# The front of an attention and expert kernel, reordered, with the third weight bound taken from TensorE products

### Which function is being tuned?

```python
x = x + xattn(layernorm(x), ctx_512, ctx_512, Wq, bq, Wk, bk, Wv, bv, Wo, bo)   # x (8, 256, 128), ctx (8, 64, 64), 16 heads of 8
x = x + ffn(layernorm(x), Wg, Wu, Wd)                                           # Wg, Wu (8, 128, 512), Wd (8, 512, 128)

def xattn(q, k, v, ...):          # q @ Wq + bq, k @ Wk + bk, v @ Wv + bv, split in 16 heads
    attn = softmax(qh @ kh.T / sqrt(8))
    return concat(attn @ vh) @ Wo + bo

def ffn(x, Wg, Wu, Wd):           # all 8 experts, summed
    for wg, wu, wd in zip(Wg, Wu, Wd):
        acc = acc + (silu(x @ wg) * (x @ wu)) @ wd
    return acc
```

### Which lines change?

All of it is in the front and the first steps. The down weights' bound comes from Gram products like the other two (32 more products of 128 columns), and the four passes of squares on ScalarE, with the VectorE steps behind them, go. The softmax sums of batches 0 and 1 are formed in a bank of their own ahead of the values, the output bias is added by a product with a row of ones, the query and key work of the second chunk moves behind the first step, the second chunk's row statistics move behind batch 0's second norm, and loads, memsets and Gram products stand in another order. The second chunk's normed rows are still written by ScalarE (`second_rows`).

```diff
             sp.dma_start(x_by_b[:, 1:2], x_view[:, 1:2]).then_inc(s_x[1], 16)
-            weights(0)
-            weights(2)
+            weights(0, (2, 0, 1))
+            weights(2, (2, 0, 1))
             rows(1)
             sp.dma_start(wo_sb[:, :], Wo).then_inc(s_wo, 16)
             sp.dma_start(bo_sb[:, :], bo.partition_broadcast(P)).then_inc(s_bo, 16)
             for e in range(4, E, 2):
-                weights(e)
+                weights(e, (0, 1))
+            for e in range(4, E, 2):
+                weights(e, (2,))
...
             pool.wait_ge(s_cst, 2)
             pool.memset(k_rows[96:P, :, :, :].bitcast(F32), 1.0).then_inc(s_krow, 1)
-            pool.memset(k_rows16[96:P, :, :, :], A_TOP).then_inc(s_krow, 1)
+            pool.wait_ge(s_krow, 1)
+            pool.memset(v32[:, :, :, :], 0.0).then_inc(s_vz, 1)
+            pool.memset(nmax_parts[:, :, :, :], 0.0).then_inc(s_np, 1)
+            pool.memset(v_ones_all2[:, :], 0.0).then_inc(s_vone, 1)
+            for j in range(2):
+                for a in range(2):
+                    pool.wait_ge(s_vone, 2 * j + a + 1)
...
 
-            def clear():
-                pool.memset(v32[:, :, :, :], 0.0).then_inc(s_vz, 1)
+            def first_norm_rows(b):
+                pool.wait_ge(s_rstd, b + 1)
+                for t in range(T * b, T * b + T):
+                    pool.tensor_scalar(xn[:, t, :], x_sb[:, t, :], mv[:, t, 0:1], rstd[:, t:t + 1], ALU.subtract, ALU.mult).then_inc(s_xn, 1)
...
-            def down_squares(n, scratch):
-                act.wait_ge(s_w[n][2], 16)
-                nc.scalar.activation(scratch, w32[:, 2, 2 * n:2 * n + 2, :], ACT.Square, accum_out=wsq[:, n:n + 1]).then_inc(s_wsq, 1)
 
...
             first_rows_T(1)
             for j in range(2):
                 first_values_copy(j)
-            down_squares(0, prob[:, 0:2, :])
+            act.wait_ge(s_ctx, 16)
+            squares(0, ctx_sb.rearrange("p n d -> p (n d)"), P, gated[1][:, 0:KT_TILES * DC])
+            act.wait_ge(s_wk, 32)
+            squares(1, wk_sb[:, :], DC + 1, gated[0][0:DC + 1, 0:D])
+            nc.scalar.activation(sums[:, 4:5], bq_sb[:, :], ACT.Square).then_inc(s_sq, 1)
             for r in range(R):
                 first_query_high(1, r)
             for r in range(R):
                 shift_rows(0, r, MT0_BANK)
             for r in range(R):
                 exps(0, r, SH0_BANK[0][r])
-            down_squares(1, prob2[:, 0:2, :])
             for r in range(R):
                 shift_rows(1, r, MT0_BANK)
             for r in range(R):
                 exps(1, r, SH0_BANK[1][r])
             act.wait_ge(s_table, 1)
             nc.scalar.activation(silu_c[:, :], half_c[:, :], ACT.Silu).then_inc(s_table, 1)
+            rows2(0)
             for t in range(4):
                 second_rows(t)
-            rows2(0)
-            act.wait_ge(s_o_ps, 1)
-            down_squares(2, prob[:, 0:2, :])
-            rows_T(1)
-            down_squares(3, prob[:, 2:4, :])
-            act.wait_ge(s_scaled, 3)
-            query_high(1)
             rows_high(0)
             act.wait_ge(s_ws, 1)
             weight_high(0, 0)
+            rows_T(1)
             rows_high(1)
             weight_high(1, 0)
...
-                    if i == 1:
-                        act.wait_ge(s_ws, 2)
-                        weight_high(2, 0)
-                    if i == 2:
+                    if i == 3:
                         values_copy(2 * CB, B, 2)
-                    if i == 3:
+                    if i == 5:
...
@@ -753,6 +751,16 @@
                 dve.wait_ge(s_nmh, b + 1)
                 nc.vector.tensor_tensor(lo, nmax[:, :, :, :], nmax_parts[:, :, :, 0:J], ALU.subtract).then_inc(s_nml, 1)
 
+            def first_sums_inverse(b):
+                dve.wait_ge(s_os_ps, b + 1)
+                dve.wait_ge(s_wo_ps, b)
+                nc.vector.reciprocal(r_sum[:, :], ps[:, ONES0_BANK, 0:LQ]).then_inc(s_rs, 1)
+
+            def first_norm_out(b):
+                dve.wait_ge(s_o_ps, b + 1)
+                dve.wait_ge(s_rs, b + 1)
+                nc.vector.tensor_tensor(oT[:, :], ps[:, O_BANK[b], 0:LQ], r_sum[:, :], ALU.mult).then_inc(s_o, 1)
+
             def norm_out(b):
...
-            bounds_squared()
             row_max(1, 0, 2, S0_BANK[1][0])
             row_max(1, 2, 4, S0_BANK[1][2])
             max_parts(1)
+            first_sums_inverse(0)
+            first_norm_out(0)
+            bounds_squared()
             bounds()
-            norm_stats(4, 8, s_x[2])
-            norm_out(0)
             residual(0)
             norm2(0)
+            norm_stats(4, 8, s_x[2])
 
...
-            def gate_up_factors():
+                nc.vector.tensor_scalar(wnormd[:, 0:3], ident[0:3, 0:3], wnormd[:, 3:4], None, ALU.mult).then_inc(s_wd, 1)
+
+            def weight_scales():
+
                 dve.wait_ge(s_wb_ps, 1)
-                nc.vector.tensor_scalar(wnorm[:, 0:2], ps[:, GRAM_BANK, 0:2], 1e-24, 1e24, ALU.max, ALU.min).then_inc(s_wm1, 1)
-                scale_steps(0, 2, 2)
+                nc.vector.tensor_scalar(wnorm[:, :], ps[:, GRAM_BANK, 0:3], 1e-24, 1e24, ALU.max, ALU.min).then_inc(s_wm1, 1)
+                dve.wait_ge(s_wm1, 2)
+                nc.vector.tensor_scalar(wexp[:, :].bitcast(I32), wnorm[:, :].bitcast(I32), 24, 23, ALU.logical_shift_right, ALU.logical_shift_left).then_inc(s_wm1, 1)
+                dve.wait_ge(s_wm1, 3)
+                nc.vector.tensor_scalar(wexp[:, :], wexp[:, :], 2.0 ** 65, None, ALU.mult).then_inc(s_wm1, 1)
+                dve.wait_ge(s_wm1, 4)
+                nc.vector.reciprocal(fac[:, 4:7], wexp[:, :]).then_inc(s_wm1, 1)
...
 
-            norm_out(1)
-            weight_norms()
+            first_sums_inverse(1)
+            first_norm_out(1)
             residual(1)
             norm2(1)
+            weight_norms()
             weight_norms_all()
-            gate_up_factors()
+            weight_scales()
+            second_rows2()
             rows_low(0)
-            second_rows2()
             weight_low(0, 0)
             rows_low(1)
             weight_low(1, 0)
-            query_low(1)
-            key_parts(0)
...
                         y_add(c - 1)
+                    if i == 0:
+                        query_low(1)
+                        key_parts(0)
                     if i == 1:
-                        down_factors()
                         weight_low(2, 0)
-                    if i in (6, 8):
-                        key_parts(i // 2 - 2)
+                        factors()
...
                 mm.then_inc(s_st_ps, 1)
+
+            def first_sums(b):
+                pe.wait_ge(s_p, n_exp(b, R - 1))
+                pe.wait_ge(s_rs, b)
+                for a in range(2):
+                    for r in range(R):
+                        mm = nc.tensor.matmul(ps[32 * r:32 * r + 32, ONES0_BANK, 0:LQ], v_ones_all2[:, 16 * a:16 * a + 32], prob_of(b)[:, r, LQ * a:LQ * a + LQ],
+                                              start=(a == 0), stop=(a == 1))
+                mm.then_inc(s_os_ps, 1)
+
+            def first_values(b):
+                for a in range(2):
+                    for r in range(R):
+                        mm = nc.tensor.matmul(ps[32 * r:32 * r + 32, O_BANK[b], 0:LQ], v32[:, b, r, 16 * a:16 * a + 32], prob_of(b)[:, r, LQ * a:LQ * a + LQ],
+                                              start=(a == 0), stop=(a == 1))
+                mm.then_inc(s_o_ps, 1)
 
             def values(b):
                 pe.wait_ge(s_p, n_exp(b, R - 1))
@@ -1055,7 +1073,9 @@
             def project(b):
                 pe.wait_ge(s_o, b + 1)
                 for t in range(T):
-                    mm = nc.tensor.matmul(ps[:, O_BANK[b], D * t:D * t + D], oT[:, P * t:P * t + P], wo_sb[:, :], start=True, stop=True)
+                    mm = nc.tensor.matmul(ps[:, O_BANK[b], D * t:D * t + D], oT[:, P * t:P * t + P], wo_sb[:, :], start=True, stop=b >= CB)
+                    if b < CB:
+                        mm = nc.tensor.matmul(ps[:, O_BANK[b], D * t:D * t + D], ones_all[0:1, :], bo_sb[0:1, :], start=False, stop=True)
                 mm.then_inc(s_wo_ps, 1)
 
...
                     w = w_top[:, m, 2 * (F * 2 * n + P * k) + 1:2 * (F * 2 * n + P * k) + 2 * P:2]
-                    mm = nc.tensor.matmul(ps[:, GRAM_BANK, P * m:P * m + P], w, w, start=(n == 0 and m == 0 and k == 0), stop=(n == E // 2 - 1 and m == 1 and k == 2 * FT - 1))
-                if n == E // 2 - 1 and m == 1:
+                    mm = nc.tensor.matmul(ps[:, GRAM_BANK, P * m:P * m + P], w, w, start=(n == 0 and m == 0 and k == 0), stop=(n == E // 2 - 1 and m == 2 and k == 2 * FT - 1))
+                if n == E // 2 - 1 and m == 2:
                     mm.then_inc(s_gr_ps, 1)
...
                     pe.wait_ge(s_vsb, 2)
                 first_queries(1, r)
             pe.wait_ge(s_nm, 2)
+            weight_gram(0, 0)
             maxima_T(0, MT0_BANK)
+            weight_gram(0, 1)
```

(178 more changed lines are left out.)

51 lines of the change are left out of this document (24 added, 27 removed).

### What did one profiled run look like?

The page is one execution under the profiler, slowest core; times in us unless marked ns, Lnnn a source line. Parts: engine busy times, 40 slices in busy tenths (PEclk is TensorE's granted clock), DMA queues, the critical chain, the costliest instruction groups (busy, mean ns, idle before and its releaser), DMA issues.

```text
span 338.0 us, 5459 instructions
## 1 busy us (share of the span) xinstructions
PE 321.6 (95%) x1838; PEld 167.0 (49%) x1838; DVE 225.8 (67%) x402; ACT 238.6 (71%) x439; POOL 194.3 (57%) x219
## 2 busy tenths in 40 slices
PE   7899779998999999999999999999999999999995
PEld 7677434444454345554544444454545444444464
DVE  6977898978877656666859678877664443343334
ACT  4878586699867766697855766787865765665664
POOL 6251387564754774776456764554565765556563
PEclk9979999999999999999999999999999999999999
DMA  3993100000001000000001000000000000000000
GB/s 107 351 354 110 40 8 2 0 0 2 2 11 30 19 2 8 23 3 0 2 13 44 4 3 31 0 3 0 2 1 3 0 0 31 2 0 0 4 0 31
DMA packets 14880, 10.51 MB, mean 31 GB/s; under 512 B 3842, under 2 KB 12804, under 8 KB 14852
## 3 DMA queue, kind: packets, MB, share of 16 engines
q1 hardware_dynamic: 14194, 10.13, 10.0%
q10 hardware_dynamic: 658, 0.04, 0.1%
HBM read 7.74 MB, written 1.05 MB: 26 GB/s over the span
## 4 chain that ended last, share of the span: by engine, by line
PE 70%; DVE 11%; ACT 8%; issue 6%; POOL 4%; POOLq 0%; DVEq 0%; ACTq 0%
PE ps L1175 19%; PE ps L1172 19%; PE ps L1169 19%; PE ps L1051 3%; PE ps L1042 2%; POOL hl L427 2%; ACT hh L613 2%; PE ps L1028 2%; DVE nmax L742 2%; DVE h L903 2%; DVE w L785 2%; PE ps L982 1%; DVE r_sum L758 1%; ACT w L550 1%; POOL rstd L365 1%
## 5 line engine op out<-in xcount | busy, mean ns | idle before, releaser
L427 POOL TENSOR_TENSOR hl<-h,hh 128x512 f16<-128x512 f32 (+1 forms) x131 | 149.3, 1143 | 112.3 <-ACT hh L613 112.1
L903 DVE SCALAR_TENSOR_TENSOR h<-ps,fac,sg 128x512 f32<-128x512 f32 (+1 forms) x81 | 58.4, 722 | 62.4 <-ACT sg L604 61.6
L1172 PE MATMUL ps<-xh,w 128*128 128x512 f16 (+1 forms) x264 | 98.4, 373 | 1.3 <-DVE w L785 1.2
L1169 PE MATMUL ps<-xh,w 128*128 128x512 f16 (+1 forms) x264 | 98.4, 373 | 0.9 <-ACT xh L547 0.5
L1175 PE MATMUL ps<-xl,w 128*128 128x512 f16 (+1 forms) x264 | 98.4, 373 | 0.0
L604 ACT ACTIVATE sg<-ps,fac 128x512 f32<-128x512 f32 (+1 forms) x81 | 53.8, 664 | 44.6 <-PE ps L1175 44.5
L613 ACT CAST hh<-h 128x512 f16<-128x512 f32 (+1 forms) x132 | 79.0, 598 | 4.3 <-DVE h L903 2.8
L1175 PE MATMUL ps<-hl,w 128*128 128x512 f16 (+1 forms) x132 | 49.2, 373 | 1.7 <-POOL hl L427 1.7
L906 DVE SCALAR_TENSOR_TENSOR gated<-sg,ps 128x512 f32<-128x512 f32 x51 | 34.9, 684 | 22.1 <-ACT sg L606 21.6
L1172 PE MATMUL ps<-hh,w 128*128 128x512 f16 (+1 forms) x132 | 49.1, 372 | 0.3 <-DVE w L785 0.3
L1169 PE MATMUL ps<-hh,w 128*128 128x512 f16 (+1 forms) x132 | 49.2, 373 | 0.1
(11 more groups left out here) (164 smaller groups left out, 321.1 us busy)
## 6 DMA issues: line engine op xcount, KB each, us to landing
w<-in_L_ffn_Wg SPq DMA_DIRECT2D x4, 512.0 KB, 7.9
w<-in_L_ffn_Wu SPq DMA_DIRECT2D x4, 512.0 KB, 8.5
w<-in_L_ffn_Wd SPq DMA_DIRECT2D x4, 512.0 KB, 9.2
x_sb<-in_x SPq DMA_DIRECT2D x3, 256.0 KB, 9.2
q_op<-q_hi SPq DMA_DIRECT2D x24, 32.0 KB, 1.9
out_rows<-y_sb SPq DMA_DIRECT2D x3, 256.0 KB, 2.1
q_op<-q_lo SPq DMA_DIRECT2D x12, 32.0 KB, 1.9
k_op<-k_rows SPq DMA_DIRECT2D x24, 8.0 KB
```

Of the source, the lines that this page charges most:

```text
L427: pool.tensor_tensor(hl[i % 4][:, cols], h32[:, i % 4, cols], hh[i % 4][:, cols], ALU.subtract).then_inc(s_hl, 1)
L903: nc.vector.scalar_tensor_tensor(out=h32[:, i % 4, cols], in0=ps[:, 2 + u % 2, cols], scalar=fac[:, 1:2], in1=sg[i % 2][:, cols], op0=ALU. ...
L1169: nc.tensor.matmul(dst, w16[:, m, e, cols], hi, start=start, stop=False)
L1172: nc.tensor.matmul(dst, w16[:, 3 + m, e, cols], hi, start=False, stop=False)
```

### What were the times without the change?

| what | value |
|---|---|
| time, median of 3 | 339.11 us (338.88 to 339.21) |
| profiled execution, its own time and its span | 339.85 us, 338.0 us |
| PE (TensorE) busy | 321.6 us, 95% |
| ACT (ScalarE) busy | 238.6 us, 71% |
| DVE (VectorE) busy | 225.8 us, 67% |
| POOL (GpSimd) busy | 194.3 us, 57% |
| DMA | 10.51 MB, most of it in the first 30 us |

### Faster or slower?

Change in run time: +3.4%.

| | before | with the change |
|---|---|---|
| time, median | 339.0 us (338.87 to 339.21, 4 runs) | 350.64 us (348.94 to 351.64, 4 runs) |
| ratio | | 1.0338, interval 1.0296 to 1.0379 |
| profiled execution, its own time and its span | 339.85 us, 338.0 us | 350.83 us, 348.9 us |
| PE busy | 321.6 us, 95% | 328.8 us, 94% |
| ACT busy | 238.6 us | 234.8 us |

What follows compares the result with a forecast made beforehand. With PE nearly full from about 50 us, the change could act only on the first step's start and the thin stretch behind it. 339.1 + 1.3 (later first step) - 0.5 (behind it) = 339.9 us, range 337.4 to 341.4.

Steps and rivals of the forecast that it cites:

- the end of the second batch's exponentials: Softmax of batch 1 before the first step: the last exponentials were put about 1 us earlier.
- the 40 Gram products: On PE behind the second projection: 2.4 us, where 32 (2.01 us) ran under the second reciprocal before.
- 0.5 us back: Stretch behind the first step: DVE loses about six small down-scale steps (1.1 us), keeps three; queries and keys move within it.
- the reciprocal: Second reciprocal on DVE: held by row statistics and scales' arithmetic, it moves up only about 0.6 us, to 28.0.
- the chain to the scales: From the Gram diagonal to the scales: about 3.5 us alone instead of 4.55, scales near 37.0 instead of 35.3.
- the start of the Gram products: On PE before the first step: the 40 products follow the second projection and end near 33.4 instead of 30.5.
- The first step, forecast for 38.5 us: After scales, two norm rows, transpose and copy: first step near 38.5, 1.3 us later than at 37.2.
- the forecast for the whole: Whole kernel: 339.1 + 1.3 - 0.5 = 339.9 us, range 337.4 to 341.4.
- The gains that the forecast counted: Before the first step: about 0.9 us of products hide under the 1.76 us reciprocal; first exponentials start some 0.7 us sooner.

### Why was the prediction wrong?

It said 339.9 us, a range of 337.4 to 341.4, slower with a chance of 0.49. The kernel takes 350.64: the side was right, the size was not, and the range missed by 9 us.

**The main cause was not in the sum at all: the query bias arrives late.** The forecast put the end of the second batch's exponentials about 1 us earlier than in the kernel before. They ended 2.6 us later, at 28.86 us instead of 26.29. The change moves the loads of the query bias on ScalarE's queue: two behind the table load, where they still go out from 2.09 us on, and two behind the copies of the transposed context. These lines fall in a gap of the diff shown. The last load was issued at 5.30 us instead of 3.60 and took 7.6 us to land instead of 4.1. By then the weight loads, 512 KB each, were queued ahead of it: while it was under way the core's DMA engines moved 265 GB/s, against 71 during the same load before. That the weight loads are what held it is read from this order and these rates; no run took them away. ScalarE stood still for 4.7 us, waiting for all four loads, and everything behind the first queries with it. With only these loads moved in the kernel before, it took 344.67 us instead of 338.86; with only these loads put back in the changed kernel, the loss over the kernel before fell from 11.6 to 6.0 us, and the exponentials ended at 25.13 us, 1.2 earlier than before, as forecast. So the late bias is 5.6 of the 11.6 us, half of the result. The prediction's arithmetic begins behind the first queries and takes what feeds them as unchanged; it did not look at the bias loads. The Trainium skill, page "DMA: Bandwidth & Descriptors", section "Issuing engines are not separate DMA queues", says that transfers started by different engines run on the same 16 DMA engines and interleave. This trace agrees: the bias came from ScalarE's queue, the weights from SyncE's, and its landing time grew from 4.1 to 7.6 us.

**PE's clock was left out too.** All durations in the sum were taken from rows at full clock. The changed front leaves PE idle in more places: 3.3 us ahead of the first scores at 14.0 us, and 1.3 of the 2 us from 32 us on. Behind both the granted clock went to about 0.50, the 1.2 GHz level, and the 40 Gram products that were put at 2.4 us took 4.45. With the bias loads put back, the products took 2.47 us, but the clock was at 0.50 from 38 to 44 us, over the first steps. With 26 idle transposes added in PE's waits the clock stayed at 1.00 there and the loss over the kernel before fell from 6.0 to 3.7 us, so about 2.3 us are the clock's part of what the bias left (the intervals of these two runs overlap). A part of the bias's own 5.7 us is the clock's as well: in the kernel before with late loads, the first step came 4.6 us later and the time rose by 5.8. The Trainium skill, page "TensorE: Matmul & The Clock Gate", section "Part 1: The HAM clock gate", says that half rate is the default state and that activity releases it. The trace agrees: the granted clock was 0.52 from 16 to 18 us, behind PE's 3.3 us without work, and 1.00 from 18 us on, after PE had been busy since 14.04.

**"0.5 us back" behind the first step had the wrong sign.** The prediction counted the few small steps that VectorE loses and put the moved query and key work at nothing. That work is not free: in the changed kernel the second chunk's high queries were written at 51.2 us instead of 33.8, the key operands then held GpSimd just when the first down product needed its low half (PE waited 1.4 us for it, and 1.9 us with the bias loads put back), and the scores waited 0.7 us for the copies of the queries. With that work ahead of the first step again, on top of the early bias and the busy PE, the kernel took 340.32 us instead of 342.76: 2.4 us.

Taken in this order, the parts are 5.6 us for the bias, 2.3 for the clock, 2.4 for the query and key work and 1.3 for the rest. They lean on each other, so another order of undoing could share them out differently.

**Of the rest, the reciprocal and the chain to the scales held once the bias was early; the start of the Gram products did not.** With the bias loads put back the second reciprocal started at 28.33 us where 28.0 was forecast, and the chain from the diagonal to the scales took 3.5 us, as forecast. The 40 Gram products ended at 34.8 and not 33.4. The forecast let them start at 31.0, but the projection ahead of them held PE from 30.6 to 32.3: with the output bias added by products it took 1.7 us, where the four products of the kernel before took 0.6. That 1.1 us was put at nothing. The first step, forecast for 38.5 us, came at 40.15 at a low clock and at 39.55 with PE kept busy.

With the bias, the clock and the query work mended the kernel took 340.32 us, 1.3 us over the kernel before; the forecast for the whole was a loss of 0.8. That these are close is in part luck, since the forecast was for the kernel with the query work behind the first step and with the projection's added products left out. The first step of the mended kernel came at 40.28 us, 3.1 later than before, of which only 1.3 reach the end. That remainder, in which 21 idle transposes are contained, was not split further by a run. The gains that the forecast counted, the sums ahead of the values and the squares gone from ScalarE, show in the exponentials' end (1.2 us earlier), but the row statistics behind them leave only 0.3 us of it at the second reciprocal (28.33 instead of 28.59), and the diagonal of the Gram products was then taken at 34.82 us instead of 30.73. Filling PE's wait with the Gram products instead of leaving them behind the projection gave 1.4 us with the bias early, with intervals that overlap, and 3.2 us with it late.

### What carries over to other kernels?

A small load that starts a chain belongs ahead of the bulk loads, on whatever queue it is issued: look in a diff first for loads that move, and price each by the landing time it will have among what is then under way, not by the one it had. When a reordered front leaves PE idle where it was busy, price the products behind it at both clock levels. And work that is moved behind a start which everybody waits for is not free: follow it through every engine and copy to the wait that it ends.

### What did the runs show of the hardware?

- A bias load of 512 bytes, one number to a partition, landed 3.9 to 4.1 us after its issue at 3.6 us. Issued behind the first weight loads, it took 7.6 us (issued at 5.30), 6.9 us (at 5.59) and 8.5 us (at 5.68).
- In the changed kernel with only its bias loads put back, the granted clock fell to 0.50 at 38 us, where the longest gaps on PE in the 10 us ahead of that were 1.6 us (until 30.64) and 1.0 us (until 36.02). In the kernel before, with PE busy 3.9 of the 6 us from 44 to 50, it stayed at 1.00.
- The time of single executions of one kernel went with their mean granted clock: with the bias loads put back, 343.0 us at 0.995, 344.26 at 0.989, 345.54 at 0.984 and 347.41 at 0.980. The kernel before took 339.06 us in the median, and 341.74 and 342.78 in two executions at 0.988 and 0.984.
